# Last layer of a four-layer attention kernel: one output projection for two batches, and an earlier third subtraction

## What was changed

The divided output of a batch goes into `QB` beside that of the batch of the same pair: 64 columns for each, of which 56 are used. The weights of each projecting matmul become 120 columns wide instead of 56, and the projection runs after the fourth unit of a pair instead of after the second of each batch: four times instead of eight. GpSimd clears `QB` once, before the last layer. VectorE adds the first batch's rows from PSUM to the residual; the second batch's rows lie on partitions 64 to 119 and are copied to partitions 0 to 55 first. The third subtraction of unit u now stands in front of the maxima of chunks 0 to 3 of unit u + 1, not behind them. A further mark counts the new copy.

```diff
@@ -139,7 +139,7 @@
         return self.base + self.k
 
 
-MARKS = 32
+MARKS = 33
 
 
 class Ring:
@@ -246,7 +246,7 @@
         V3 = VV[:, :, 0:(CH + 1) * D].rearrange("p b (c d) -> p b c d", d=D)
         ACC = sb("ACC", [128, 2, 2, UNIT])
         QT = ACC[:, :, :, :].rearrange("p a b n -> p (a b n)")[:, 0:ROLLS * T].rearrange("p (n t) -> p n t", n=ROLLS)
-        QB = sb("QB", [D, NH, HQ])
+        QB = sb("QB", [D, NH, 2, HQ])
         QP = sb("QP", [D, 2, NH * NQ])
         ST = sb("ST", [128, 2, (CH + 1) * UNIT])
         SU = ST[:, :, :].rearrange("p u (c n) -> p u c n", n=UNIT)
@@ -275,7 +275,6 @@
         RB = XNT[:, :]
         EA = mats[0:CK, 0:4 * UNIT].rearrange("p (c n) -> p c n", c=4)
         SB = SUB[:, 2, :]
-        O3 = QB[:, :, 0:NQ]
         pm = sb("pm", [PAIR, 2])
         rdu = sb("rdu", [PAIR, 4])
         rdp = sb("rdp", [PAIR, PAIRS])
@@ -476,7 +475,7 @@
 
 
             for name in ("nat_used0", "nat_used2", "v3_ready", "xt_made", "k_ps2", "w3_turned", "w3_folded", "scores_out",
-                         "tail2", "tr_used2", "p_ready2", "tail0", "tail1", "tail3"):
+                         "tail2", "tr_used2", "p_ready2", "tail0", "tail1", "tail3", "y_ready3"):
                 pool.sem_inc(S(name), PRIME)
             pool.sem_inc(S("ct_saved"), 16)
             pool.sem_inc(S("pv_ready2"), PV_PRIME)
@@ -663,6 +662,7 @@
             for k in range(NT, 2 * NT):
                 weights(NB // 2 - 1, k)
             pool.wait_ge(S("moe_done"), 2)
+            link(pool.memset(QB[:, :, :, :], 0.0))
 
             pool.wait_ge(S("xn_ready"), 8)
             link(pool.tensor_tensor(LN_[:, :, :], XN2[:, :, :],
@@ -972,11 +972,12 @@
                     pe.matmul(TR[:, 0, 0:UNIT], pick[:, :], SB, start=True, stop=True)\
                       .then_inc(S("sums_spread3"), 1)
 
-                def project(b):
-
-                    y = TR[0:NQ, 0, 128:256]
+                def project():
+
+                    y = TR[0:HQ + NQ, 0, 128:256]
                     for h in range(NH):
-                        mm = pe.matmul(y, O3[:, h, :], M3[:, h, :], start=(h == 0), stop=(h == NH - 1))
+                        mm = pe.matmul(y, QB[:, h, :, :].rearrange("p a q -> p (a q)")[:, 0:HQ + NQ], M3[:, h, :],
+                                       start=(h == 0), stop=(h == NH - 1))
                     mm.then_inc(S("y_ready3"), 1)
 
                 def first_scores_wait(done, b):
@@ -990,7 +991,7 @@
                     first, last = isinstance(u, int) and u == 0, isinstance(u, int) and u == UNITS - 1
                     drain = isinstance(u, int) and u == UNITS
 
-                    complete = s % 2 == 1 and not (isinstance(u, int) and u < 3)
+                    complete = s == 5
 
                     def part(p):
                         if not first:
@@ -1012,7 +1013,7 @@
                         scores(2)
                         scores(3)
                     if drain:
-                        pe.wait_ge(S("tail3"), NB - 1 + PRIME)
+                        pe.wait_ge(S("tail3"), NB - 2 + PRIME)
                     if not second:
                         sums_spread(u - 2)
                     part(1)
@@ -1022,7 +1023,7 @@
                     scores(7)
                     if not drain and complete:
                         pe.wait_ge(out_made, u - 1 + 2 * PRIME)
-                        project(b - 1)
+                        project()
                     prep = not (last or drain) and not (isinstance(b, int) and b == NB - 1)
                     part(2)
                     scores(8)
@@ -1035,7 +1036,7 @@
                         pe.wait_ge(out_made, u - 1 + 2 * PRIME)
                         sums_spread(u - 1)
                         pe.wait_ge(out_made, u + 2 * PRIME)
-                        project(NB - 1)
+                        project()
 
                 ring = Ring(0, 0)
                 prepare(ring, 0)
@@ -2015,27 +2016,29 @@
                         ins = dve.tensor_tensor(w, w, TR[0:NQ, 1, 0:UNIT], ALU.subtract)
                     ins.then_inc(S("shifted3"), 1)
 
-                def output(cnt, u, b, up):
+                def output(cnt, u, pair, half, up):
 
                     o = (PO, PM)[up][:, 0:UNIT]
                     dve.wait_ge(S("sums_spread3"), u + 1)
-                    if not (isinstance(u, int) and u < 2):
-                        stand(dve, S("y_ready3"), b)
+                    stand(dve, S("y_ready3"), pair + PRIME)
                     dve.wait_ge(chain, cnt.mark(dve.reciprocal(RB, TR[:, 0, 0:UNIT])))
-                    dve.tensor_tensor(O3[:, 8 * up:8 * up + 8, :], o.rearrange("p (h q) -> p h q", q=NQ),
+                    dve.tensor_tensor(QB[:, 8 * up:8 * up + 8, half, 0:NQ], o.rearrange("p (h q) -> p h q", q=NQ),
                                       RB.rearrange("p (h q) -> p h q", q=NQ), ALU.mult).then_inc(out_made, 1)
 
-                def add(b):
-
-                    dve.wait_ge(S("y_ready3"), b + 1)
-                    xb = X[:, bass.ds(b, 1), :].rearrange("p a d -> p (a d)")
-                    dve.tensor_tensor(xb, TR[0:NQ, 0, 128:256], xb, ALU.add).then_inc(S("tail3"), 1)
+                def add(cnt, pair):
+
+                    dve.wait_ge(S("y_ready3"), pair + 1 + PRIME)
+                    xb = [X[:, bass.ds(2 * pair + a, 1), :].rearrange("p a d -> p (a d)") for a in range(2)]
+                    dve.tensor_tensor(xb[0], TR[0:NQ, 0, 128:256], xb[0], ALU.add).then_inc(S("tail3"), 1)
+                    moved = cnt.mark(dve.tensor_copy(ZS[0:NQ, 0, :], TR[HQ:HQ + NQ, 0, 128:256]))
+                    dve.wait_ge(chain, moved)
+                    dve.tensor_tensor(xb[1], ZS[0:NQ, 0, :], xb[1], ALU.add).then_inc(S("tail3"), 1)
 
                 def slot(cnt, ring, i, s):
                     u, b = 4 * i + s, 2 * i + s // 2
                     first, last = isinstance(u, int) and u == 0, isinstance(u, int) and u == UNITS - 1
                     drain = isinstance(u, int) and u == UNITS
-                    complete = s % 2 == 1 and not (isinstance(u, int) and u < 3)
+                    complete = s == 5
                     prep = not (isinstance(b, int) and b >= NB - 1)
                     running = {}
 
@@ -2045,22 +2048,20 @@
 
                     second = first or isinstance(u, int) and u == 1
                     if drain:
-                        output(cnt, u - 2, b - 1, s % 2)
-                        output(cnt, u - 1, b - 1, (s - 1) % 2)
-                        add(NB - 1)
+                        output(cnt, u - 2, i, 1, s % 2)
+                        output(cnt, u - 1, i, 1, (s - 1) % 2)
+                        add(cnt, i)
                         return
                     column_max(cnt, u)
                     shift(u, s % 2, 0)
                     shift(u, s % 2, 1)
                     if not second:
-                        output(cnt, u - 2, b - 1, s % 2)
-                    for c in range(4):
-                        maxima(c)
+                        output(cnt, u - 2, i, (s - 2) // 2, s % 2)
                     shift(u, s % 2, 2)
-                    for c in range(4, 10):
+                    for c in range(10):
                         maxima(c)
                     if complete:
-                        add(b - 1)
+                        add(cnt, i)
                     for c in range(10, chunks):
                         maxima(c)
                     if not last:
```

## The computation

```python
# x: (8, 1500, 128) context; latents: (8, 56, 128), normed residual; 16 heads of 64
xn, latn = layernorm(x, ln1), layernorm(latents, ln2)
q = latn @ Wq
k, v = split(concatenate([xn, latn], axis=1) @ Wkv)       # 1556 keys
weight = softmax(einsum('bhld,bhnd->bhln', q * s, k * s))  # s = 64 ** -0.25
out = einsum('bhln,bhnd->bhld', weight, v)
return out @ Wo                                            # added to the residual
```

## Where the time went without the edit

| what | value |
|---|---|
| median of three executions | 2058.3 us |
| the profiled execution, its own time | 2057.74 us |
| its span in the profile | 2056.0 us |
| TensorE matmuls, busy | 1696.4 us (83%) |
| VectorE, busy | 1426.5 us (69%) |
| ScalarE, busy | 1031.3 us (50%) |
| GpSimd, busy | 701.2 us (34%) |
| mean granted TensorE clock | 0.893 |

### Profiler output for the unedited kernel

One profiled execution on the slowest core, in us unless ns is written; L12 is line 12 of the kernel. 1 busy time (PEld: TensorE's weight loads), 2 busy tenths in 40 slices (PEclk: granted clock), 3 DMA queues, 4 the chain that ended last, 5 costly groups with the idle time before them and its releaser, 6 DMA issues.

```text
span 2056.0 us, 33245 instructions
## 1 busy us (share of the span) xinstructions
PE 1696.4 (83%) x11260; PEld 963.3 (47%) x11260; DVE 1426.5 (69%) x2438; ACT 1031.3 (50%) x1531; POOL 701.2 (34%) x333
## 2 busy tenths in 40 slices
PE   6999899699999795667767767676587999999987
PEld 3666566466666542333334434344333444444444
DVE  3666665355555433999999999999334777777762
ACT  3566556366666431555555555555225545445530
POOL 3000050133425001576766666666202222122210
PEclk9999999699999896788888888888588999999997
DMA  3101141011211003101101101100000000000000
GB/s 100 46 32 45 45 110 46 16 68 55 71 63 45 2 0 84 31 5 32 36 5 31 35 4 31 35 0 21 1 0 15 16 16 15 15 15 15 0 0 5
DMA packets 20700, 62.12 MB, mean 30 GB/s; under 512 B 3397, under 2 KB 10615, under 8 KB 20601
## 3 DMA queue, kind: packets, MB, share of 16 engines
q1 hardware_dynamic: 17576, 53.50, 7.7%
q0 software_dynamic: 3024, 7.40, 1.4%
HBM read 48.38 MB, written 12.52 MB: 30 GB/s over the span
## 4 chain that ended last, share of the span: by engine, by line
PE 58%; DVE 16%; issue 15%; ACT 6%; DMA 2%; POOL 2%; DVEq 1%; SPq 1%; ACTq 0%; POOLq 0%
PE TR L801 8%; PE PS L785 6%; PE PS L924 6%; PE PS L1107 5%; DVE m L2117 4%; PE PO L819 4%; PE PO L951 4%; PE PS L753 3%; PE PS L1324 2%; PE PM L951 2%; PE PS L748 2%; DMA CT<-ctx_transposed 2%; PE PM L1312 2%; DVE VV L2121 2%; PE TR L979 2%
## 5 line engine op out<-in xcount | busy, mean ns | idle before, releaser
L1107 PE MATMUL PS<-KTT,QP 128*128 128x500 f32 x336 | 243.8, 886 | 134.1 <-ACT ST L1632 114.5
L643 POOL TENSOR_SCALAR ST<-ST,limit 128x1500 f32<-128x1500 f32 x56 | 227.6, 4065 | 215.9 <-DVE limit L2181 215.9
L801 PE MATMUL TR<-ident,ST 112*125 112x112 f32 x1536 | 222.3, 281 | 1.5 <-issue 0.8
L801 PEld LDWEIGHTS TR<-ident,ST 112*125 112x125 f32 x1536 | 193.8, 191 | 60.8 <-issue 59.0
L1454 ACT ACTIVATE ST<-TR 125x448 f32<-125x448 f32 x256 | 138.6, 542 | 152.2 <-PE TR L801 152.2
L1107 PEld LDWEIGHTS PS<-KTT,QP 128*128 128x128 f32 x336 | 90.4, 284 | 257.7 <-issue 150.5
L2117 DVE MAX8 m<-VV 128x8 f32<-128x750 f32 x224 | 202.8, 926 | 0.0
L1445 ACT ACTIVATE ST<-ST,least_r 112x1500 f32<-112x1500 f32 x128 | 196.7, 1537 | 7.4 <-DVE least_r L1849 7.4
L647 POOL TENSOR_TENSOR ST<-ST 128x1500 f32<-128x1500 f32 x56 | 188.7, 3369 | 15.6 <-POOL ST L643 15.4
L924 PE MATMUL PS<-QP,KTT 128*125 128x448 f32 (+1 forms) x416 | 172.2, 546 | 16.8 <-ACT ST L1539 16.2
L1539 ACT ACTIVATE ST<-PS 125x448 f32<-125x448 f32 (+1 forms) x208 | 110.5, 541 | 142.4 <-PE PS L924 142.1
(11 more groups left out here) (336 smaller groups left out, 3185.1 us busy)
## 6 DMA issues: line engine op xcount, KB each, us to landing
NAT<-in_ctx SPq DMA_DIRECT2D x20, 750.0 KB
CT<-ctx_transposed SPq DMA_DIRECT2D x12, 750.0 KB, 10.6
ctx_transposed<-CT SPq DMA_DIRECT2D x8, 750.0 KB, 3.3
ctx_normal<-NAT SPq DMA_DIRECT2D x8, 750.0 KB
NAT<-ctx_normal SPq DMA_DIRECT2D x8, 750.0 KB
big<-in_L_ffn_W POOLq DMA_DIRECT2D x2, 2048.0 KB, 12.7
ST<-in_ctx SPq DMA_DIRECT2D x4, 750.0 KB
ST<-ctx_transposed SPq DMA_DIRECT2D x4, 750.0 KB, 4.4
```

Of the source, the lines that this page charges most:

```text
L643: pool.tensor_scalar(P[:, k % 2, :], SC[:, k % 2, :], limit[:, k % 2:k % 2 + 1], None, ALU.is_ge).then_inc(S("reached"), 1)
L801: mm = pe.transpose(TR[0:CK, (k + r) % 2, m * PAIR:(m + 1) * PAIR], RP[0:PAIR, k % RING, c * CK:(c + 1) * CK], ident[0:PAIR, 0:PAIR])
L1107: mm = pe.matmul(PS[:, n, 0:500], QP[:, par, 128 * j:128 * j + 128], KTT[:, par, n * 500:(n + 1) * 500], start=True, stop=True)
```

## Timing with the edit

Change in run time: -1.6%.

The changed kernel took 2024.17 us (median of four runs, 2023.83 to 2024.96), against 2057.11 us for the kernel before on the same chips: a ratio of 0.9837, with a 95% interval of 0.982 to 0.9854. The profiled execution took 2024.52 us, with a span of 2022.8 us, 33.2 us under the span before, and a mean granted clock of 0.894, against 0.893 before.

The account below looks back on a forecast made before the run. The prediction took TensorE to bound the last layer: 17.3 us from removed projections plus 12 us from gaps, minus 2.8 us of costs, gives 26.5 us less than 2058.3; it predicted 2032 us, between 2023 and 2043.

Parts of the forecast that it names:

- TensorE is the limit: In the last layer, TensorE bounds the time: busy 48.29 of 50 us at the full granted clock.
- the gap comes from the third subtraction standing behind the 3.40 us pair maxima: Before the scores in units without a projection, TensorE waits 1.71 us; moving the subtraction starts ScalarE's third exponential 3.4 us earlier.
- the subtraction would not be held up beside GpSimd's sum: In the last layer, VectorE's third subtraction reads PSUM, so GpSimd's 3.98 us sum beside it should not stretch it.
- units which lose their projection do not get the gap: Last-layer units that lose their projection should not stall on TensorE either, given the earlier subtraction; no separate size.
- The size of the gap: TensorE's wait before the scores in seven last-layer units: 1.71 us each, 12 us in all.
- The cost of wider weights: In four last-layer projections, wider weights cost about 0.4 us each, 1.6 us, from 125 against 113 ns a record.
- The last unit's projection: In the last unit of the loop, its projection goes and saves 6.43 us of the chain.
- The copy and the second addition: On the path only in the drain, these add about 0.7 us.
- The clearing: GpSimd's clearing beside the layer norm may cost 0.5 us.
- The way to end slower: TensorE without gaps gets half the clock for 55 us, leaving 2085 us; slower by over 0.3% had chance 0.03.

Follow-up runs that it names:

- the order alone: The kernel before with only the third subtraction moved in front of the pair maxima, all eight projections kept; 2043.3 us, a ratio of 0.9927.
- the pairing alone: The changed kernel with the third subtraction put back behind the pair maxima, four projections of two batches each; 2046.35 us, a ratio of 0.9946.

## Looking back

### Why the prediction was right, and where its sum was too small

The main cause: TensorE is the limit of the last layer, and the change took work and gaps from TensorE itself. In the profiles the kernel fell by 33.2 us: 13.9 us are gaps of 2.0 us in seven units, closed by the earlier subtraction; 11.6 us are three projections in the loop at 3.85 us, with what they cost the work behind them; 7.6 us is the last unit without its projection; about 1.2 us are the projections that stayed, each cheaper by 0.14 to 0.37 us; about 0.9 us were added by the clearing and the start, the copy and the second addition (33.4 us, against 33.2 measured). The measured time is 2024.17 us, a ratio of 0.9837 (0.982 to 0.9854); forecast were 2032 us, between 2023 and 2043, so it lies 1.2 us above the lower end.

Point by point:

- That TensorE is the limit: right. With the order alone changed the kernel took 2043.3 us and a unit without a projection went from 27.73 to 25.74 us; after the whole change TensorE is busy for 50.00 of 50 us.
- That the gap comes from the third subtraction standing behind the 3.40 us pair maxima (VectorE's maxima of chunks 0 to 3, two at a time): right, and it has a second condition that the prediction only touched. With the subtraction left behind the maxima, but GpSimd's sum cut from 1792 to 56 columns, the maxima took 1.08 us and the last layer was as short as with the whole change (423.56 against 423.51 us). Of the 3.40 us, 2.3 us are a wait for GpSimd. The Trainium skill, SBUF — State Buffer, section SBUF: two separate sides, says that a VectorE instruction with two SBUF inputs and a GpSimd instruction that reads SBUF exclude each other for the whole instruction. The trace agrees: the maxima ended at 1805.07 us, 0.95 us after GpSimd's sum (1804.12 us).
- That the subtraction would not be held up beside GpSimd's sum, since one of its inputs lies in PSUM: right, 2.01 us (1684.98 to 1686.99 us) with the sum running all through it (1683.45 to 1687.45 us).
- That units which lose their projection do not get the gap: right, but only because both halves were made. With the pairing alone the kernel took 2046.35 us, and such a unit took 26.05 us instead of 24.03 us. Each of the three projections that left the loop's other units had been hiding a 2.0 us wait, so in the last layer the halves alone give 13.8 and 14.1 us, and together 33.9 us.
- The size of the gap, 1.71 us seven times, 12 us: mis-sized. It measured 1.99 us, 13.9 us in all; the idle time alone (1.72 us in the unit looked at) leaves out that the ten score records around it took 2.52 and 1.91 us, and without the gap 4.16 us.
- The cost of wider weights, 0.4 us for each projection: wrong in sign, and the worst step of the sum. A projection went from 3.63 to 3.49 us, and the ten records behind it from 4.15 to 3.96 us. The rate of 125 ns a record was read from twelve transposes and did not carry over: inside the projection the weight loads start every 0.107 us at 56 columns and every 0.109 us at 120 (from the loads shown further down). With the weights cut to 56 columns again in the changed kernel, both went back, to 3.63 and 4.15 us. So the saving sits at the two borders of the projection. The Trainium skill, TensorEngine Tiling (Array Packing), section Key Properties, says that a change of tiling mode drains TensorE; with 56 columns every projection stands between 125- and 128-wide neighbours, and the two borders fit that rule. No run here tells that mechanism from another that hangs on the width.
- The last unit's projection, 6.43 us: mis-sized. It gave 7.6 us, since the wait for the divided output (3.81 us) went with the projection, and a shorter one behind it (2.78 us, for GpSimd's last addition) took its place.
- The copy and the second addition behind the closing projection, 0.7 us: about right; from the end of the closing projection to the end of the span it is 27.2 us before (2028.8 to 2056.0) and 27.8 us after (1995.0 to 2022.8). The clearing, 0.5 us: the first scores of the layer came 0.2 us later (1565.57 against 1565.36 us), which can't be told from the noise of the stages ahead (in the profiles of the other edits it was 1564.69 to 1569.71 us).
- The way to end slower, half the clock on a TensorE without gaps for 55 us, priced at 2085 us (55 us on top of the forecast 2032 make 2087): did not come. The granted clock stayed at 1.00 in each 50 us stretch from 1600 to 1950 us.

Together the terms came to 26.5 us where 33.2 us were measured: 2.8 us from the wide projections (1.6 us of cost forecast, 1.2 us of gain found), 1.9 us from the size of the gap, 1.2 us from the last unit, 0.7 us from the ten records behind each lost projection, the rest from small terms.

### What to carry to other kernels

Work that the busiest engine does while it would otherwise wait hides that wait: before taking it away, look at a stage where it is absent, and mend the wait in the same step. Where an instruction of VectorE on two SBUF tensors takes three times its usual duration (here 3.40 against 1.08 us), look for a GpSimd instruction beside it; here a subtraction with one input in PSUM took its usual 2.01 us in that place. When a chain is priced from idle times, the distance between two equal points of neighbouring units gives the true cost; the idle time alone was 14% short here.

### What the runs showed of the hardware that was not expected

A matmul group with 56-column weights between wider neighbours costs more than the same group with 120 columns: 3.63 against 3.49 us in the chain, and 4.15 against 3.96 us for the ten records behind it, although its weight loads are shorter. All records of the projection by duration (ns, minimum, median, maximum), in the changed kernel:

```profile
L979 PEld LDWEIGHTS TR<-big,QB x128: 183/183/323, 1710.9 to 1994.6; 128*120 128x120 f32 x128
L979 PE MATMUL TR<-big,QB x128: 272/273/570, 1711.3 to 1994.7; 128*120 128x128 f32 x128
```

And with the narrow weights:

```profile
L979 PEld LDWEIGHTS TR<-big,QB x128: 126/130/218, 1711.3 to 1997.7; 128*56 128x56 f32 x128
L979 PE MATMUL TR<-big,QB x128: 272/273/462, 1711.3 to 1997.8; 128*56 128x128 f32 x128
```

The loads grow from 130 to 183 ns and the matmuls stay at 273 ns, so with 128 moving columns the longer f32 load did not show in the time. The timeline of the loads has the borders. With 120 columns, where the last load of the scores ahead starts at 1710.51 us:

```profile
1710.88 0.18 PEld L979 LDWEIGHTS TR<-big,QB 128*120 128x120 f32 x1 [0.19 <-DVE QB L2025]
1711.26 3.46 PEld L979 LDWEIGHTS TR<-big,QB 128*120 128x120 f32 x31 [0.19 <-issue]
1714.64 0.30 PEld L951 LDWEIGHTS PO<-ST,VV 125*128 125x128 f32 x2
```

And with 56 columns, in the kernel before, where the last load of the scores ahead starts at 1773.62 us:

```profile
1774.46 3.45 PEld L979 LDWEIGHTS TR<-big,QB 128*56 128x56 f32 x32 [0.65 <-DVE QB L2025]
1778.09 0.30 PEld L951 LDWEIGHTS PO<-ST,VV 125*128 125x128 f32 x2 [0.18 <-issue]
```

The first load of the group starts 0.37 us behind the last one of the scores at 120 columns and 0.84 us behind it at 56; the divided output was there in time (it was made at 1773.77 us). With the weights cut to 56 columns in the changed kernel it is 0.84 us again (1710.51 to 1711.35). The first load behind the group starts 0.10 us after the group's last load at 120 columns and 0.31 us after it at 56. In between the spacing is nearly the same (30 steps in 3.28 us, 31 steps in 3.32 us).

GpSimd pays on its side as well: with the maxima moved, GpSimd's small addition (56x448) went from 1.14 to 1.79 us on average in the last layer, off the path.
